# Three stages of a two-layer transformer rewritten: attention in pairs of heads across batches, top-1 experts with a turned inner layer, and another order of the opening of latent attention

**Trace summary.** One profiled execution on the slowest core, in us unless ns is written; L12 is line 12 of the kernel. 1 busy time (PEld: TensorE's weight loads), 2 busy tenths in 40 slices (PEclk: granted clock), 3 DMA queues, 4 the chain that ended last, 5 costly groups with the idle time before them and its releaser, 6 DMA issues. The chain is left out here.

```text
span 1956.5 us, 33248 instructions
## 1 busy us (share of the span) xinstructions
PE 1382.0 (71%) x10228; PEld 917.8 (47%) x10228; DVE 1018.5 (52%) x3536; ACT 834.2 (43%) x2118; POOL 487.8 (25%) x730
## 2 busy tenths in 40 slices
PE   4999468885672899999994688857726647833583
PEld 3556324443341677777773344434413444522352
DVE  2566346666323555555553566753236854256433
ACT  2445225553222666666662265522226522233222
POOL 1111301111673000000002111116622324415353
PEclk9999659997897999999996699959967868976597
DMA  5000300000112300000000000011110001100111
GB/s 176 13 13 11 116 6 7 5 5 22 40 50 66 104 3 3 3 3 3 3 3 8 4 9 5 3 29 47 48 49 1 2 23 30 32 24 0 34 37 58
DMA packets 54643, 53.48 MB, mean 27 GB/s; under 512 B 7832, under 2 KB 46240, under 8 KB 54560
## 3 DMA queue, kind: packets, MB, share of 16 engines
q1 hardware_dynamic: 46624, 36.18, 6.0%
q0 software_dynamic: 7936, 16.27, 2.8%
HBM read 30.34 MB, written 15.93 MB: 24 GB/s over the span
## 5 line engine op out<-in xcount | busy, mean ns | idle before, releaser
L465 POOL DMA_INDIRECT rows_y<-e_yb,e_p_index x124 | 122.4, 987 | 128.0 <-ACT e_yb L2310 79.7
L459 POOL DMA_INDIRECT e_xg<-rows_x,e_p_index x124 | 122.0, 984 | 116.3 <-DVE e_p_index L425 79.8
L1115 ACT ACTIVATE lt_wts<-lt_psum_keys 128x768 f32<-128x768 f32 x128 | 104.3, 815 | 98.5 <-PE lt_psum_keys L964 98.5
L1225 DVE TENSOR_REDUCE lt_mx<-lt_psum_rows 128x2 f32<-128x256 f32 x144 | 60.8, 422 | 122.4 <-PE lt_psum_rows L964 122.4
L1394 PE MATMUL e_psum_bank<-e_W,e_tT 128*128 x156 | 93.1, 680 | 44.2 <-ACT e_tT L1446 40.5
L1681 ACT ACTIVATE at_wts<-at_masked,at_nmax 128x128 f32<-128x128 f32 (+1 forms) x256 | 113.0, 445 | 4.1 <-DVE at_nmax L1730 3.2
L2354 DVE TENSOR_SCALAR e_hT<-e_psum_bank,e_b 128x128 f32<-128x128 f32 x184 | 51.8, 344 | 120.0 <-PE e_psum_bank L2245 120.0
L1496 DVE TENSOR_TENSOR e_hid<-e_silu,e_psum_bank 128x256 f32<-128x256 f32 x78 | 32.9, 421 | 153.6 <-ACT e_silu L1456 153.6
L1725 DVE COPY at_wtsT<-at_psum_bank 128x384 f32<-128x384 f32 x128 | 71.4, 558 | 73.7 <-ACT at_sizes L1673 55.1
L1226 DVE TENSOR_REDUCE lt_mx<-lt_psum_rows 128x2 f32<-128x512 f32 x144 | 98.0, 680 | 0.0
L211 POOL TENSOR_TENSOR at_var<-at_mv,eps 128x2 f32<-128x2 f32 x8 | 1.6, 197 | 386.6 <-DVE at_mv L204 386.6
(11 more groups left out here) (439 smaller groups left out, 3837.7 us busy)
## 6 DMA issues: line engine op xcount, KB each, us to landing
e_y<-rows_y SPq DMA_DIRECT2D x24, 256.0 KB, 4.1
lt_xin<-tokens SPq DMA_DIRECT2D x20, 128.0 KB, 2.0
rows_x<-tokens SPq DMA_DIRECT2D x1, 2496.0 KB, 14.3
e_W<-in_L_ffn_w SPq DMA_DIRECT2D x2, 1024.0 KB, 7.5
rows_x<-e_tn SPq DMA_DIRECT2D x8, 256.0 KB, 2.3
e_W<-in_L_ffn_W SPq DMA_DIRECT2D x1, 2048.0 KB
rows_x<-e_xn SPq DMA_DIRECT2D x8, 256.0 KB, 2.3
e_xg<-rows_x,e_p_index POOLq DMA_INDIRECT x124, 2.5
```

Source lines behind the costliest of these rows:

```text
L459: self.nc.gpsimd.indirect_dma_start(self.xg[b % SLOTS][:], None, self.m.rows_x, at)\
L465: self.nc.gpsimd.indirect_dma_start(self.m.rows_y[0:self.places.K * ROWS_X, :], at, self.yb[b % STORES][:], None)\
L1115: nc.scalar.activation(wts[:, n % 4, :, :], key_unit[:, :, 0:3 * P], ACT.Exp, scale=float(DL) ** -0.5).then_inc(key_free.sem, 1)
```

**Old kernel.**

| what | value |
|---|---|
| time, median of 3 runs | 1953.67 us (1951.65 to 1955.9) |
| the profiled execution's own time; its span | 1958.46 us; 1956.5 us |
| busy in the span: PE, DVE, ACT, POOL | 1382.0, 1018.5, 834.2, 487.8 us |
| attention: start of x's copy in the first and the eighth batch | 641.0, 991.8 us |
| attention, stretch 841.9 to 892.0 us (one batch, 50.1 us): PE, DVE, ACT busy; granted clock | 45.73, 29.08, 32.76 us; 1.00 |
| stretch 1075 to 1110 us (latent attention): PE busy; granted clock | 19.96 us; 0.57 |
| latent attention, L1003, products with four 32-column tiles side by side, 128x256 and 128x128, whole span | x1024, 62.4 us busy |
| attention, L1644, 128x128 products in a row, in the same batch | x32, 3.8 us busy |
| top-1 experts, first and last start of L2237 | 1625.0, 1923.3 us |

**Task.**

```python
# causal attention: 8 batches of S=256, 16 heads of 64
scores = einsum('bhqd,bhkd->bhqk', q, k) / sqrt(64)
w = softmax(where(causal, abs(scores), -inf)); o = einsum('bhqk,bhkd->bhqd', w, v)
return o.transpose(0, 2, 1, 3).reshape(b, s, H * DV) @ Wo + bo
...
# latent attention (inside the top-2 block): RMS norm, down to 64, rope, 16 heads of 4, causal softmax, up to 128
c = rmsnorm(x, g1) @ w_down; q = rope(split(c @ wq)); k = rope(split(c @ wk)); v = split(c @ wv)
...
# top-1 experts: D=128, F=512, E=8
h = relu(einsum('te,td,edf->tf', onehot, xn, W1) + b1[idx])
y = (einsum('te,tf,efd->td', onehot, h, W2) + b2[idx]) * gates
```

**Modification.** In attention, two heads that share a block of 128 partitions are processed together: their score products use 64 partitions each, their products with V write turned output into 64 partitions each, and the inverse totals are spread by GpSimd, transposed by TensorE, copied by ScalarE and multiplied in by VectorE. The projections and opening scores of the next batch are placed inside the present one. In the top-1 experts the first layer's weights are the stationary operand (ScalarE copies the block's expert into a tile first), so the hidden layer comes out turned; ScalarE and VectorE each finish half of it. In latent attention the clears are split by parity, the front of batch 1 is placed between the row products of batch 0, those alternate between two PSUM units, and the casts of constants are made once. Cut to its core:

```diff
--- before.py
+++ after.py
@@ latent_attention, GpSimd, TensorE @@
+            def clear(parity):
+                nc.gpsimd.memset(vz[parity][:], 0.0)
                 nc.gpsimd.memset(ks[parity][:], 0.0)
-                nc.gpsimd.memset(qs[parity][:], 0.0)
-                last = nc.gpsimd.memset(vz[parity][:], 0.0)
-            last.then_inc(cleared.sem, 1)
-            pool.wait_ge(cleared.sem, 1)
-            for parity in range(2):
+                nc.gpsimd.memset(qs[parity][:], 0.0).then_inc(cleared.sem, 1)
+                pool.wait_ge(cleared.sem, 2 * parity + 1)
                 nc.gpsimd.memset(vz[parity][:, :, :, DL:DL + 1], 1.0)
-                last = nc.gpsimd.memset(ks[parity][:, :, :, KQ:KQ + 3], 1.0)
-            last.then_inc(cleared.sem, 1)
-            pool.wait_ge(cleared.sem, 2)
-            def front(f, parity):
+                nc.gpsimd.memset(ks[parity][:, :, :, KQ:KQ + 3], 1.0).then_inc(cleared.sem, 1)
+                pool.wait_ge(cleared.sem, 2 * parity + 2)
...
-            front(0, 0)
-            front(1, 1)
+            clear(0)
+            scales(0)
+            nc.gpsimd.memset(pvs[:], 1.0)
+            clear(1)
+            stacks(0, 0)
+            scales(1)
+            stacks(1, 1)
             with pool.Fori(0, NB // 2) as half:
-                front(half * 2 + 2, 0)
-                front(half * 2 + 3, 1)
+                scales(half * 2 + 2)
+                stacks(half * 2 + 2, 0)
+                scales(half * 2 + 3)
+                stacks(half * 2 + 3, 1)
...
-            for f in range(2):
-                if f:
-                    pe.wait_ge(*qT_ready(f - 1))
-                front_in(f)
-                front_down(f)
-                front_qkv(f)
-                front_kT(f, f)
-                front_qT(f, f)
+            front_in(0)
+            front_down(0)
+            front_qkv(0)
+            front_kT(0, 0)
+            front_qT(0, 0)
             for n in range(NP):
-                rows(0, 0, n)
-            for g in range(NG):
-                turn(0, 0, g)
+                rows(0, 0, n, (row_unit, key_unit))
+                if n == 0:
+                    front_in(1)
+                elif n == 1:
+                    front_down(1)
+                elif n == 2:
+                    front_qkv(1)
+                elif n == 3:
+                    turn(0, 0, 0)
+                elif n == 5:
+                    turn(0, 0, 1)
+                elif n == 7:
+                    turn(0, 0, 2)
+                    front_kT(1, 1)
+            front_qT(1, 1)
+            turn(0, 0, 3)
+            pe.wait_ge(cleared.sem, 4)
...
@@ latent_attention, VectorE @@
+            front_in(0)
+            if first:
+                nc.vector.tensor_copy(m.ident_bf[:], m.ident)
+                nc.vector.tensor_copy(m.mask_q[:], m.mask_rows)
+                nc.vector.tensor_copy(m.mask_k[:], m.mask_cols)
+                nc.vector.tensor_copy(m.before_bf[:], m.before)
+                nc.vector.tensor_copy(m.counting_bf[:], m.counting).then_inc(cast.sem, 1)
+            front_split(front_rope(0))
+            front_stack(0, 0)
             for n in range(NP):
-                maxima(0, n)
+                maxima(0, n, (row_unit, key_unit))
                 if n % 2:
                     maxima_in(0, 0, n // 2)
+                if n == 0:
+                    front_in(1)
+                elif n == 3:
+                    roped = front_rope(1)
+                elif n == 4:
+                    front_split(roped)
+                elif n == 6:
+                    front_stack(1, 1)
...
@@ attention @@
+            def spread(i, g):
+                pool.wait_ge(*rtotal_ready(i, g + 1))
+                if not isinstance(i, int) or i or g >= 2:
+                    pool.wait_ge(*rows_done(i, g - 1))
+                nc.gpsimd.tensor_tensor(idle[:, g:g + 1], m.eps[:, 0:1], m.minus_one[:, 0:1], ALU.mult)
+                nc.gpsimd.tensor_copy(wide[:, g % 2], rtotal[:, :, 4 * g:4 * g + 4].unsqueeze(3).to_broadcast([P, TB, 4, DH]))\
+                  .then_inc(wide_ready.sem, 1)
...
+                rows = [slice(h * DH, (h + 1) * DH) for h in range(2)]
+                to = [banks[2 * n % 4 + h] for h in range(2)]
+                for h in range(2):
+                    nc.tensor.matmul(to[h][:, 0:P], qT[rows[h], n, 0:P], kT[rows[h], n, 0:P], start=True, stop=True)
+                for h in range(2):
+                    last = nc.tensor.matmul(to[h][:, P:3 * P], qT[rows[h], n, P:S], kT[rows[h], n, :], start=True, stop=True)
+                last.then_inc(scores_done.sem, 1)
...
+                at = n % 2 * S
+                for t, (src, to) in enumerate(((slice(0, S), slice(at, at + S)), (slice(S, S + P), slice(at + P, at + S)))):
+                    for h in range(2):
+                        c = (2 * n + h) * DH
+                        nc.tensor.matmul(ps_o[h * DH:(h + 1) * DH, to], v[:, t, c:c + DH], wtsT[:, 2 * n % 4 + h, src],
+                                         start=t == 0, stop=t == 1)
...
+            def totals(i, g, last_batch=False):
...
+                for j in range(2):
+                    for t in range(TB):
+                        at = j * S + t * P
+                        last = nc.tensor.transpose(ps_r[:, at:at + P],
+                                                   wide[:, g % 2, t, 2 * j:2 * j + 2, :].rearrange("p h d -> p (h d)"), m.ident)
+                last.then_inc(rows_done.sem, 1)
...
+            def batch(i, prev, following):
+                end = following is None
+                for n in range(NP):
+                    if n + 2 < NP:
+                        scores(i, n + 2)
+                    elif not end:
+                        scores(following, n + 2 - NP)
+                    turn(i, n, end)
+                    if n:
+                        values(i, n - 1)
+                    elif prev is not None:
+                        values(prev, NP - 1)
+                        totals(prev, 3)
+                    if n == 0:
+                        pe.wait_ge(*wtsT_ready(i, 1))
+                        project_q(i, 2, 0)
+                        project_v(i, 2, 1)
+                    elif n == 1:
+                        if prev is not None:
+                            output(prev)
+                    elif n == 2:
+                        totals(i, 0)
+                        pe.wait_ge(*wtsT_ready(i, 3))
+                        project_k(i, 3, 0)
+                        project_v(i, 3, 1)
+                    elif n == 3:
+                        pe.wait_ge(*wtsT_ready(i, 4))
+                        project_q(i, 3, 0)
+                        if not end:
+                            turn_x(following, i)
+                    elif n == 4:
+                        totals(i, 1, end)
+                        if not end:
+                            pe.wait_ge(*xT_ready(following))
+                            pe.wait_ge(*wtsT_ready(i, 5))
+                            project_k(following, 0, 0)
+                            project_q(following, 0, 1)
+                    elif n == 5:
+                        if not end:
+                            pe.wait_ge(*wtsT_ready(i, 6))
+                            project_k(following, 1, 0)
+                            project_v(following, 0, 1)
+                    elif n == 6:
+                        totals(i, 2)
+                        if not end:
+                            pe.wait_ge(*wtsT_ready(i, 7))
+                            project_q(following, 1, 0)
+                    elif n == 7:
+                        if not end:
+                            pe.wait_ge(*wtsT_ready(i, 8))
+                            project_k(following, 2, 0)
+                            project_v(following, 1, 1)
+            batch(0, None, 1)
+            with pe.Fori(0, NB - 2) as prev:
+                batch(prev + 1, prev, prev + 2)
+            batch(NB - 1, NB - 2, None)
+            values(NB - 1, NP - 1)
+            totals(NB - 1, 3)
+            output(NB - 1)
...
@@ attention, VectorE @@
+            def heads(i, g):
+                dve.wait_ge(*rows_ready(i, g + 1))
+                nc.vector.tensor_tensor(oT[:, 2 * g:2 * g + 2, :].rearrange("e p s -> e (p s)"), ps_o[:],
+                                        inverse[:, g % 2, :], ALU.mult)\
+                  .then_inc(oT_ready.sem, 1)
...
+            def batch(i, prev, following):
+                for n in range(NP):
+                    if n % 2:
+                        inverse_totals(i, n // 2)
+                    turned_weights(i, n)
+                    if n + 2 < NP:
+                        maxima(i, n + 2)
+                    elif following is not None:
+                        maxima(following, n + 2 - NP)
+                    if n == 0:
+                        if prev is not None:
+                            heads(prev, 3)
+                        projected_v(i, 2, 1)
+                    elif n == 1:
```

(149 more changed lines are left out.)

428 lines of the change are left out of this document (226 added, 202 removed).

**Effect.** Faster: a run takes 8.7% less time than it did.

The kernel after takes 1784.4 us (median of 4 runs, 1782.58 to 1786.36) against 1954.44 us: ratio 0.9132, 95% interval 0.9116 to 0.9148, 170 us less. The profiled execution took 1785.33 us, its span 1783.5 us. TensorE is busy 98.7 us less in sum, and the span is 173.0 us shorter.

What follows compares the result with a forecast made beforehand. Attention was taken as bound by TensorE, with VectorE in a circle after the change. Gains of 85 us in attention, 27 in top-1 experts and 42 in latent attention's openings sum to 154, so 1800 us; range 1760 to 1845 us.

Steps and rivals of the forecast that it cites:

- attention: Attention: 38 to 40 us a batch in place of 50.1, over eight batches a gain of about 85 us.
- the experts: Top-1 experts: 0.6 us off each of 46 blocks of 3.67 us, a gain of 27 us.
- latent attention's openings: Latent attention, two openings: waits for clears and the late second front leave the path, about 21 us each, 42 us.
- Attention's TensorE work: Attention: paired scores take half of some 14 us, V products about 6 of 18; TensorE needs some 33 us a batch.
- The circle over VectorE: Attention: VectorE's copies, maxima and emptied projections precede the next transposes; about 1 us of wait in each of eight pairs.
- the transposes and the wait on ScalarE: Top-1 experts, each block: four transposes (0.60 us) and a wait of 0.54 us on ScalarE go.
- That discount: Top-1 experts: ScalarE gains a weight copy and a register load, so only 0.6 us a block was taken off.
- the wait on the clears ahead of the first front: Each latent attention opening: TensorE waits for the clears about 7 us too long, which comes off the path.
- the second front: Each latent attention opening: it begins 14.4 us behind the first front, and this comes off the path.
- the risk on the slow side: Attention's clock at half speed: 33 us become 66, attention 127 us slower, 2012 us in all; called unlikely, any slowdown 0.03.

**Why the prediction was right, and which of its terms were not.**

The time, 1784.4 us against 1800 forecast, came out by terms that missed in both directions: attention was forecast at 85 us and gave 71, the experts at 27 and gave 54 or a little less (27.9 and 25.8 us in stretches that hold a little besides), latent attention's openings at 42 and gave 40 by themselves (19.4 and 20.4 us), 47 with the long stretches around them. That the misses in attention and in the experts had opposite signs is luck; added up with one sign they would have been 41 us.

**Main cause of the outcome: attention.** It is 71.0 of 173.0 us. The change has two parts there: the products of two heads run side by side in the two halves of TensorE's array, and the seam between batches is gone, since the next batch's projections and first scores are placed inside the present one. Neither part alone gives the gain. Four kernels, from the first load of x to the last batch's normalization, one trace each: as before 411.3 us; in pairs side by side but with the seam put back 391.2 us; without a seam but with both heads of a pair in one half of the array 399.3 us; both together 340.3 us. Against before that is 20 us, 12 us, and 71 us; repeated traces of the same stage differed by 2 to 4 us. The same order shows in single batches at a granted clock of 1.00: 49.8, 47.5, 48.3 and 40.9 us. With a seam, TensorE has little work but waits for its turn (busy 39.0 of 47.5 us a batch); without one but one head behind the other, it has hardly a wait but too much work (47.37 of 48.27 us). Only together do fewer TensorE microseconds meet a schedule that lets them count (37.82 of 40.9 us). A kernel with both put back was not run; before stands for it, though it differs from after in smaller things too, such as how the output is turned and scaled.

**Attention's TensorE work was forecast too low, at 33 us a batch, and was 37.8.** The prediction took each line's busy time as its cost: 14 us for the scores, 18 for V. Busy time of a line is the union of its instructions' latencies, and neighbours overlap in it. By the starts, a pair of heads cost 1.42 us for scores, 0.66 for transposes and 1.22 for V, and 0.85, 0.81 and 0.80 after: 0.84 us less in a pair, 6.7 in a batch, where 12.7 were forecast. The transposes even grew. The Trainium skill, "TensorEngine Tiling (Array Packing)", Key Properties, states that tiles can load weights and multiply in parallel, and that a change of the tiling mode drains the engine. With the first this case agrees: 0.85 against 1.50 us for scores and 0.80 against 1.45 for V, with the same products in two halves or in one. The second fits the transposes' 0.15 us, but no run isolates it.

**The circle over VectorE was right in kind and too large.** The prediction had 1 us of wait in each of eight pairs, because the copies, maxima and projections on VectorE stand ahead of the next transposes, and so 38 to 40 us a batch; a batch took 40.9. (The sum is loose: 8 us on VectorE's 29 are 37, on TensorE's 33 they are 41.) TensorE waited 3.1 us a batch and not 8. VectorE was busy 28.9, and with further copies that made it busy 2.1 us longer the batch grew by 0.9 us. TensorE's 37.8 us is what fills the batch; how much of the 3.1 us of wait is the circle's was not measured by itself. The two misses, too little TensorE work and too strong a circle, nearly cancelled.

**Top-1 experts: forecast 0.6 us a block, measured 1.2.** The prediction named the two terms, the transposes and the wait on ScalarE, and then halved them because ScalarE gained a weight copy and a register load. That discount was the step that failed. ScalarE's own chain in a block is 0.27, 0.46, 0.62 and 0.62 us in a 2.46 us period and is off the path. Before, it was on the path by order alone. It copied a block's output and only then scaled the next input, and TensorE ran the second layer, whose output the copy awaits, behind the first layer and the transposes of later blocks; so output copy, scaling, first layer, transposes, second layer and the next output copy ran in a circle. The kernel before with only that copy moved one block later took 1918.5 us against 1950.6 on the same chip, 32 us less, and 2.86 us a block in place of 3.67. So opening the circle is worth 0.8 of the 1.2 us, and 0.4 is left for the rest, about what the four transposes cost by their starts (0.43 us). In the kernel after it is not the copy that moved: without the transposes TensorE runs the second layer one round earlier, so that ScalarE has copied the output and scaled the next input while TensorE still works on the present one.

**Latent attention: the opening as forecast.** The prediction took off 21 us a call, 7 for the wait on the clears ahead of the first front and 14.4 for the second front; from the load of the first batch to the first exponential of the loop the first call took 19.4 us less (57.2 before, 37.8 after), and from attention's end the second took 20.4 less (58.3 before, 37.9 after). The split between the two terms is less sure: with the clears back in front, the two openings were 5.1 and 6.2 us longer and not 7. The loop's first batch, with the same work, took 9.2 us in place of 13.2 in the first call, at a granted clock of 0.84 and not 0.50. That is not the change's: behind the old opening three of four first batches took 8.7 to 9.1 us too, and behind the new one one of twelve took 13.6 us at 0.50. So about 4 of the 173 us between the two traces are the luck of one call. The clock, named in the prediction as the risk on the slow side, stayed at 1.00 in attention's middle batches.

**What to carry to other kernels.**

Before costing products from a profile, take the distance between starts, not a line's busy time. Look for a circle by order: an engine that must drain one block before it prepares the next puts its short work on the path, and moving one copy gave 32 of the 54 us that the rewritten inner layer gave. Before a stretch is explained by the clock, look at the same stretch in other traces and in the other call: one slow batch proved nothing. In this kernel doubling an engine's throughput paid in full only where the schedule kept it fed, and removing a seam only where the engine had room: here 20 us, 12 us, and 71 us together.

**What the runs showed of the hardware that was not expected.**

Casts on VectorE beside GpSimd's clears were slow. The first rows are of before, where these casts ran beside no clear; the others are of after, where they ran beside them.

```profile
220.28 0.23 DVE L1180 CAST ident_bf<-consts 128x128 bf16<-128x128 f32 x1 [3.00 <-PEq L547]
220.42 0.35 DVE L1181 CAST mask_q<-consts 128x384 bf16<-128x384 f32 x1
...
236.05 0.29 DVE L1208 CAST lt_split<-lt_rope 128x256 bf16<-128x256 f32 x1
```

```profile
221.23 0.84 DVE L1282 CAST ident_bf<-consts 128x128 bf16<-128x128 f32 x1
...
221.93 1.23 POOL L874 MEMSET lt_ks<- 128x1024 bf16 x1
222.19 1.18 DVE L1284 CAST mask_k<-consts 128x384 bf16<-128x384 f32 x1
...
228.31 0.95 POOL L875 MEMSET lt_qs<- 128x1024 bf16 x1
228.34 1.07 DVE L1229 CAST lt_split<-lt_rope 128x256 bf16<-128x256 f32 x1
```

A 128x128 cast took 0.84 us in place of 0.23, and the cast of the split, which is on the opening's path, 1.07 in place of 0.29; it began 0.03 us behind a clear of 0.95 us and ended 0.15 us behind that clear's end. Another clear took 1.23 in place of 0.95. With all clears waited for first, the casts took 0.22 to 0.35 us again. The Trainium skill, "SBUF — State Buffer", section Who interferes with whom, says that casts can enter a mode with two ports, and that then whichever of VectorE and GpSimd comes first holds the shared ports for its whole instruction while the other waits; the trace agrees, as the cast of the split ended right behind the clear.

The granted clock of latent attention's first loop batch did not follow from the stretch ahead of it alone. Nearly the same products took 8.7 to 9.9 us at 0.75 to 0.86 in fourteen of sixteen cases, two in each of eight traces, and 13.2 and 13.6 us at 0.50 in the other two. One of these two came behind an opening with TensorE busy 10.5 of 20 us and the other behind one with 15.2 of 20, all at 0.50. What decides between the two isn't known from these runs. In attention, too, the same batch of the kernel before took 49.8 us at 1.00 or 50.6 at 0.97, and in pairs with the seam 47.5 or 49.1.
